# The output-bias add, the FFN-bias add and two small pieces of FFN preparation are moved to other places in a GNN + FFN layer

## The diff under test

`bo` is loaded into the free staging slot `raw[:, 1]` during pair step 3 and added by GpSimd, one 128x1024 tile at the end of each of the pair steps 4, 5 and 6. The adds of `b2` wait until the low part of the last normalized tile is made. `hidden_scale` runs on VectorE after pair step 2. The first sign slab is made by ScalarE in the last pair step as soon as the thresholds are there, and the high part of the last output-weight slab after the last pair's output.

```diff
+BO_FROM = 4
@@ allocation
-        bor = sb("bor", [P, D], F32, late)
+        bor = raw[:, 1]
@@ SyncE
             for i in range(1, PAIRS + 1):
+                if i == 3:
+                    sp.wait_ge(pool_lo, 1)
+                    sp.dma_start(bor, bo.partition_broadcast(P)).then_inc(bo_in, 16)
...
-                if k < 6:
+                if k == 3:
+                    sp.wait_ge(bo_added, NT)
+                elif k < 6:
                     sp.wait_ge(pool_lo, (1, 2 * PAIRS - 2, 2 * PAIRS - 1)[k - 3])
...
-                if k == 4:
-                    sp.wait_ge(slab_done, STAGE3)
-                    sp.dma_start(bor[:], bo.partition_broadcast(P)).then_inc(bo_in, 16)
+            sp.wait_ge(slab_done, STAGE3)
             sp.dma_start(b2r[:], b2.partition_broadcast(P)).then_inc(b2_in, 16)
@@ GpSimd
                 split_slot(0, KO + 4 + i, STAGE2 + 2 * i)
+                if i >= BO_FROM and i < BO_FROM + NT:
+                    pool.wait_ge(bo_in, 16)
+                    pool.wait_ge(h_made, 2 * NT)
+                    g.tensor_tensor(xs[:, i - BO_FROM], xs[:, i - BO_FROM], bor, ALU.add).then_inc(bo_added, 1)
...
-            pool.wait_ge(bo_in, 16)
-            pool.wait_ge(h_made, 2 * NT)
-            for n in range(NT):
-                g.tensor_tensor(xs[:, n], xs[:, n], bor[:], ALU.add).then_inc(bo_added, 1)
-
             pool.wait_ge(b2_in, 16)
             for n in range(NT):
                 pool.wait_ge(h2_made[n], 2)
+                pool.wait_ge(ln_lo, KO + 2 * NT)
                 g.tensor_tensor(xs[:, n], xs[:, n], b2r[:], ALU.add).then_inc(b2_added, 1)
@@ ScalarE, stage2
                 gamma()
+                if i == PAIRS:
+                    eng.wait_ge(gsum_all, 2)
+                    signs(0, 0, 0)
                 pv_move(p, 0)
                 pv_out(p, 0)
-                split_out(7)
                 if i == PAIRS:
                     pv_move(p, 1)
                     pv_out(p, 1)
+                split_out(7)
@@ ScalarE, after the pairs
-            eng.wait_ge(gsum_all, 2)
-            signs(0, 0, 0)
             signs(0, 0, 1)
             signs(1, 1, 0)
@@ VectorE
             for i in range(1, PAIRS + 1):
                 stage2(i)
-            hidden_scale()
+                if i == 2:
+                    hidden_scale()
```

More of the change, by code:

```diff
@@ L509, in _, with signs @@
                              bank[b][:].rearrange("p (a b c) -> p a b c", a=4, b=2), ACT.Copy).then_inc(v2_hi_made, 1)
+            def signs(t, u, m):
+                eng.wait_ge(ffn_in[m][u], (t // 2 + 1) * 16 if isinstance(t, int) else t * 8 + 16 - 8 * u)
+                wait(eng, tern_made, t * 2 + m - 3)
+                a.activation(sgn[:, m, u], stream[:, 2 * m + u], ACT.Sign, bias=thr[:, m:m + 1]).then_inc(sgn_made, 1)
             def stage2(i):
```

## What the kernel has to compute

```python
# x [384, 1024]; weights 1024x1024; 16 heads of 64 (8 pairs of heads)
x = x + gnn(layernorm(x))            # q, k, v, then wiq, wik, wiv; masked softmax; out @ wo.T + bo
h = layernorm(x)
Wq = clip(round(W / (mean(|W|) + 1e-5)), -1, 1)      # for W1 [4096, 1024] and W2 [1024, 4096]
x = x + relu(h @ Wq1.T + b1) @ Wq2.T + b2
```

## The kernel as it stood

| what | value |
|---|---|
| median time | 555.85 us |
| profiled execution | 556.06 us, span 554.0 us |
| busy in the span | PE 481.0 (87%), DVE 347.5 (63%), ACT 320.7 (58%), POOL 212.4 (38%) |
| 220 to 300 us (pairs), per 20 us | PE 17.5, DVE 14.8 to 15.4, ACT 15.2 to 15.5, POOL 6.9 to 8.6 |
| 340 to 400 us (output projection, layer norm, start of the FFN), 60 us | PE 53.05, DVE 46.21, ACT 26.41, POOL 19.82 |
| 400 to 460 us (FFN), 60 us | PE 60.00, DVE 35.59, ACT 37.67, POOL 0.00 |
| `hidden_scale` on VectorE | 349.19 to 351.47 us, eight small instructions |

### Its profile

One profiled execution on the slowest core, in us unless ns is written; L12 is line 12 of the kernel. 1 busy time (PEld: TensorE's weight loads), 2 busy tenths in 40 slices (PEclk: granted clock), 3 DMA queues, 4 the chain that ended last, 5 costly groups with the idle time before them and its releaser, 6 DMA issues.

```text
span 554.0 us, 8037 instructions
## 1 busy us (share of the span) xinstructions
PE 481.0 (87%) x2610; PEld 370.3 (67%) x2610; DVE 347.5 (63%) x751; ACT 320.7 (58%) x548; POOL 212.4 (38%) x175
## 2 busy tenths in 40 slices
PE   0699978798999478889889989968999999999992
PEld 1699978798888366777678768856555555555550
DVE  5576655555324677777777876897556556556552
ACT  5245454337676356778777865315756756756740
POOL 4767777777776133424243343731000000000001
PEclk9799989988999969999999999989999999999997
DMA  6976576756999906353645437111755665656713
GB/s 222 350 250 241 216 289 265 299 197 248 340 382 322 396 18 228 123 190 146 227 142 194 159 117 264 51 64 59 240 196 188 219 200 188 221 194 192 221 41 114
DMA packets 35796, 113.75 MB, mean 205 GB/s; under 512 B 7030, under 2 KB 9404, under 8 KB 35004
## 3 DMA queue, kind: packets, MB, share of 16 engines
q1 hardware_dynamic: 31884, 110.46, 56.1%
q0 software_dynamic: 3888, 3.01, 1.8%
HBM read 108.82 MB, written 4.62 MB: 205 GB/s over the span
## 4 chain that ended last, share of the span: by engine, by line
PE 37%; DMA 18%; DVE 18%; issue 9%; POOL 7%; ACT 7%; SPq 2%; POOLq 0%; DVEq 0%
PE bank L1188 15%; PE bank L1222 15%; DMA mask_table<-value,cell 14%; POOL mask_table L395 7%; DVE probs L818 4%; DVE pT_lo L825 3%; DVE probs L809 2%; DMA table_sb<-mask_table 2%; DMA mask_table<-zeros 2%; PE bank L1012 2%; ACT probs L539 2%; PE bank L1014 2%; PE bank L1013 2%; DVE pv_whole L835 1%; DVE hT_lo L844 1%
## 5 line engine op out<-in xcount | busy, mean ns | idle before, releaser
L395 POOL DMA_INDIRECT mask_table<-value,cell x99 | 111.8, 1129 | 37.4 <-issue 23.5
L924 DVE SCALAR_TENSOR_TENSOR tern<-stream,thr,sgn 128x1024 f16<-128x1024 f32 x64 | 83.6, 1347 | 20.6 <-PE bank L1222 20.4
L488 ACT ACTIVATE stream<-stream 128x1024 f32<-128x1024 f32 x64 | 67.5, 1056 | 49.8 <-DMA stream<-in_ffn_slabs 49.4
L1188 PE MATMUL bank<-h_hi,tern 128*128 128x384 f16 (+2 forms) x272 | 83.6, 317 | 1.8 <-DVE h_lo L944 1.8
L1188 PE MATMUL bank<-h_lo,tern 128*128 128x384 f16 (+2 forms) x272 | 83.6, 317 | 0.0
L1012 PE MATMUL bank<-hT_hi,w_hi 128*128 128x384 f32 x192 | 67.9, 354 | 14.4 <-DVE w_lo L713 9.4
L612 ACT ACTIVATE sgn<-stream,thr 128x1024 f16<-128x1024 f32 x64 | 69.6, 1133 | 0.0
L1013 PE MATMUL bank<-hT_lo,w_hi 128*128 128x384 f32 x192 | 67.3, 351 | 0.0
L1014 PE MATMUL bank<-hT_hi,w_lo 128*128 128x384 f32 x192 | 67.1, 349 | 0.0
L439 POOL TENSOR_TENSOR xs<-xs,raw 128x512 f32<-128x512 f32 x2 | 2.5, 1267 | 162.7 <-ACT raw L653 162.7
L1222 PE MATMUL bank<-tern,act_hi 128*128 128x512 f16 x192 | 57.3, 379 | 1.1 <-DVE act_lo L977 1.1
(11 more groups left out here) (146 smaller groups left out, 999.2 us busy)
## 6 DMA issues: line engine op xcount, KB each, us to landing
stream<-in_ffn_slabs SPq DMA_DIRECT2D x128, 512.0 KB, 4.4
raw<-in_w_slabs SPq DMA_DIRECT2D x56, 512.0 KB, 5.5
probs<-key_scratch SPq DMA_DIRECT2D x6, 1024.0 KB, 4.8
mask_table<-zeros SPq DMA_DIRECT2D x4, 576.0 KB, 11.2
table_sb<-mask_table POOLq DMA_DIRECT2D x3, 576.0 KB, 9.0
mask_table<-value,cell POOLq DMA_INDIRECT x99, 5.0
xs<-in_x SPq DMA_DIRECT2D x3, 512.0 KB, 4.9
out<-xs SPq DMA_DIRECT2D x6, 256.0 KB, 2.2
```

What stands on the lines that cost most here:

```text
L395: g.indirect_dma_start(out=tables[t], out_offset=bass.IndirectOffsetOnAxis(ap=cell[:, c:c + 1], axis=0), in_=value[:, c:c + 1], in_offset= ...
L488: a.activation(stream[:, g % 4], stream[:, g % 4], ACT.Abs, accum_out=gacc[:, g:g + 1]).then_inc(gamma_done, 1)
L924: v.scalar_tensor_tensor(out=tern[:, m, u], in0=stream[:, 2 * m + u], scalar=thr[:, m:m + 1], in1=sgn[:, m, u], op0=ALU.is_gt, op1=ALU.min ...
L1188: ins = t_.matmul(bank[BANK_HID + u][:, at], tern[:, 0, u, ko * P:(ko + 1) * P], h[:, ko, at], start=(ko == 0 and part == 0), stop=(ko == ...
```

## On the chip

New time over old: 1.0061, so slower.

The changed kernel takes 560.0 us (median; the kernel before 556.1 beside it). The ratio is 1.0061 with a 95% interval of 1.0035 to 1.0086, so about 3.4 us slower (3.9 by the medians). The prediction was 557 us, within 551 to 562, most likely within 1% of the kernel before.

The account below looks back on a forecast made before the run. VectorE was taken to bound between the pairs and the FFN, TensorE after that until the transposes and again in the FFN. 555.85 - 5.6 + 5.0 + 1.8 + 1.0 = 558, lowered to 557 us, between 551 and 562.

Parts of the forecast that it names:

- gain behind the pairs: Between pairs and FFN: residual adds start 5 to 6 us earlier, TensorE regains its 3.85 us wait and more, 5.6 us.
- the late `b2` adds: Start of the FFN: adds take turns with VectorE, the second ternary slab comes at about 390.2, about 5 us lost.
- the `bo` adds in the pairs' stage: Pairs' stage: three adds follow a GpSimd split while VectorE's work is on the chain, 0.6 us each, 1.8 in all.
- the scale constants there: Pairs' stage: hidden_scale costs about 1 us of its 2.3, since VectorE is busy 15 of 20 us.
- 0.9 us for eight transposes: Before the FFN: part of the 5.6 us gain, regained inside the stretched transposes, 1.97 us for eight.
- The way to a slower kernel: Pairs' stage: each bo add holds VectorE's chain 2.4 us, hidden_scale costs 2.3: 565 us; slower by over 1%: chance 0.16.
- the 1 us taken off: Pairs' stage: sum lowered from 558 to 557 us, as engines with slack should absorb some waits.

## Review

### Why the prediction was right

The prediction was 557 us where 560.0 was measured, by a sum of one gain behind the pairs (5.6 us) and three costs: the late `b2` adds (5.0), the `bo` adds in the pairs' stage (1.8) and the scale constants there (1.0). All four are there. The gain has the right size; of the costs the first and the last were too small and the middle one too large, and these errors partly cancel.

**The main cause.** The change moves the time little, and up by 0.6%, because what it wins behind the pairs (5.9 us) it pays back in two other places: 6.1 us at the start of the FFN, where TensorE waits for a slab behind the three `b2` adds, and 1.6 us and more in the pairs' stage, where it waits longer behind the scale constants. With the three adds of `b2` started as early as before, and all else changed, the kernel took 554.6 us instead of 560.0; with the FFN's scale constants computed behind the pairs again, and all else changed, 556.1 us. With both costs removed (the `b2` adds one by one in the running FFN), 549.4 us. And the kernel before with nothing but the move of the `bo` adds into the pairs' stage took 550.4 us where the kernel before took 556.3, a gain of 1.1% (between 0.4 and 1.7%).

**The gain behind the pairs: forecast 5.6 us, measured 5.9.** The prediction said that VectorE is late with the normalized tile because its ternary slabs (FFN weights made ternary, 128x1024) and GpSimd's `bo` adds take turns, and that TensorE waits for it. From the last pair's value product to the first hidden tile, the first product of the FFN, it was 31.49 us before and is 25.63 us after, and TensorE's wait of 3.85 us is gone. VectorE starts to normalize 18.27 us behind the value product instead of 23.76, which is 5.5 of the 5.9 us. The `bo` adds moved alone bring 4.9 us. Two points were missed:

- The prediction added the gain up on TensorE and counted 0.9 us for eight transposes that took 1.97 us. What stretched them was a granted clock of 1.2 GHz behind the wait (0.50 from 366.5 to 369 us), and it cost nothing there: from the start of normalizing to the first hidden tile it was 7.73 us with this fall, and 7.75 us without it in the kernel with the `bo` adds moved alone, because VectorE's chain bounds. So this part of the sum came out by luck.
- The gain is there twice: with the `bo` adds put back behind the pairs and all else changed the kernel took 559.3 us, as much as the changed one, although two slabs then take 6.45 us instead of 2.47. The earlier sign and the absent scale constants had already made VectorE early enough. Once TensorE is bound by its own output projection, further time saved on VectorE is worth nothing.

**The `b2` adds at the start of the FFN: forecast 5.0 us, measured 6.1.** The mechanism is as forecast. Three adds in a row (8.27 us) take turns with the low part of the first activation (0.96 instead of 0.56 us, which costs 0.4 us) and with two ternary slabs (6.66 instead of 2.47 us), and TensorE, which wants the second slab as soon as its first output tile is done, waits 3.8 us for it. What the forecast left out is the clock: behind this wait TensorE's granted clock is 1.2 instead of 2.4 GHz for about 3 us, which costs 1.85 us more, since TensorE bounds from here on. The waits themselves are 0.8 us shorter than forecast. The adds cost this only because of where they come: one at a time in the running FFN each still lengthens a pair of slabs by 2.1 to 2.2 us (4.58 or 4.67 instead of 2.48), but TensorE stayed busy 20.00 of 20 us, since the slabs are made ahead there.

The Trainium skill's page "SBUF — State Buffer" (section "SBUF: two separate sides") says that GpSimd and VectorE share a pair of ports under an exclusive lock, held for a whole instruction, against VectorE instructions with two SBUF inputs or in a two-port mode. The traces agree: slab makers and adds run in turns, while two low parts read from PSUM last 1.29 us with an add beside them (before the change) and without one (after it).

**The scale constants in the pairs' stage: forecast 1.0 us, measured 1.6 us and more. This term was too small.** The prediction took it that VectorE, busy 15 of 20 us, would absorb over half of their 2.3 us. But they stand right between the last low part of one pair and the first masked scores of the next, where VectorE has no gap and TensorE waits for it: 2.84 us instead of 1.26, and the step lasts 19.76 us instead of 18.18. All of the time that they take there (1.57 us) is lost. In two of the four traces of kernels with the constants in this place the granted clock fell to 1.2 GHz behind that wait, and the step lasted 21.14 and 22.58 us. The mean of the four steps is 20.8 us, 2.6 us over the step of before. The timed runs give 3.4 us (from the ratios, with an interval from about 1.6 to 5.3) for the return of the constants in the changed kernel and 2.7 us, with a wider one, in the kernel with spread `b2` adds. From the mean spans and granted clocks of the timed runs with and without the return (557.4 us at 0.9615, 554.0 us at 0.9645), about 1.8 of the 3.4 us are estimated to be lower clock. How often it fell in this very step is not known.

On this the Trainium skill's page "TensorE: Matmul & The Clock Gate" (Part 1) says that the gate knows only the half and the full rate, and that the number of slow matmuls at a kernel's start varies from run to run, because the monitor does not start with the kernel. That one wait of 2.85 us is followed by a fall in some traces and not in others would fit it.

**The `bo` adds in the pairs' stage: forecast 1.8 us, measured 0.5.** The three steps behind the first add last 18.34 to 18.38 us instead of 18.18. An add that starts right behind a split finds VectorE at work that reads PSUM for most of its 2.7 us; beside each add, one VectorE instruction (TENSOR_SCALAR on 384 columns) takes 0.60 us instead of 0.42, which is about the delay of a step. The way to a slower kernel that the prediction named, 7.2 us for these adds and 2.3 us for the scale constants, did not happen for the adds. The constants cost more than 2.3 us in the two traces with the fall, through the clock and not through VectorE's time.

**The sum with measured terms.** 556.1 - 5.9 + 6.1 + 0.5 + 2.6 (up to 3.4) gives 559.4 to 560.2 us, where 560.0 was measured. The forecast's own terms gave 558; the 1 us taken off for waits that would be absorbed was not there.

### What to carry to other kernels

Before work is taken out of one stage, ask of the place where it goes how soon the next engine wants what is made beside it: the same three adds cost 6.1 us in front of a slab that was wanted at once, and no time of TensorE where slabs are made a tile ahead. An engine's mean busy share does not show whether it has a gap at the place where work is put in; the wait of its consumer at that very instruction does (1.26 us, which became 2.84). And a change of several parts is worth testing part by part: here one part alone is 1.1% faster and the whole 0.6% slower. A fall of TensorE's clock behind a wait costs time only where TensorE then bounds: 1.85 us at the start of the FFN, nothing before the transposes.

### What the runs showed of the hardware that was not expected

TensorE's granted clock fell to half (1.2 GHz) behind a wait of only 2.85 us in two of four traces and stayed at 2.4 GHz behind the same wait in the other two; with the fall the same step was 1.4 to 2.8 us longer. Behind the wait of 3.8 us at the start of the FFN it fell in all three traces that have this wait: the hidden tile after it took 4.13, 4.45 and 5.30 us instead of 2.60. It fell as well behind the wait of 3.85 us in the kernel before, where TensorE did not bound and no time was lost.

VectorE instructions on a single column are not held up by a GpSimd add: seven of the scale constants took 0.15 us each beside one, while the eighth, on 32 columns, took 0.96 us beside it and 0.24 us without.
